# One pipeline for the experts and the output projection, with residual tiles fetched from two queues

## The diff under test

- The output projection uses the buffers, PSUM banks and order of the expert stage: heads are loaded into `XG`, transposed by `rows_in` four tiles ahead, split by ScalarE (leading) and VectorE (low), and multiplied in the same four banks.
- All loops are unrolled; GpSimd's and VectorE's small copies of indices and gates are gone.
- Ten residual buffers: tiles 0 to 9 are loaded by SyncE before the expert stage, the later ones by ScalarE's queue. The first four heads tiles are loaded during the last eight expert tiles.
- `Wo` is split in the middle of the expert stage, the leading part by ScalarE.
- The lists for the gathers are taken at the start of the last attention step instead of its end, and the first expert weights are converted before the first tiles are split.

The core of the diff (buffers, semaphores and most removed lines left out; the removed ones are in the functions above):

```diff
...
+            def load_residual(t):
+                sp.dma_start(FX[t % XS_AHEAD][:], x_f[t * P:(t + 1) * P, :]).then_inc(fx_in[t % XS_AHEAD], 16)
+
+            def load_heads(t):
+                sp.wait_ge(xg_read, NJ + t + 1)
+                sp.dma_start(XG[t % 4], ao_d[t * P:(t + 1) * P, :]).then_inc(fa_in[t % 4], 16)
+
+            for t in range(XS_AHEAD):
+                load_residual(t)
+            for j in range(NJ):
+                sp.wait_ge(yg_made, j + 5)
+                sp.dma_start(y_d[j * P:(j + 1) * P, :], YG[j % 2]).then_inc(y_out[j % 2], 16)
+                if j >= NJ - 8 and j < NJ - 4:
+                    load_heads(j - NJ + 8)
+
+            for t in range(NT):
+                if t + 4 < NT:
+                    load_heads(t + 4)
+                sp.wait_ge(fo_made, t + 1)
+                sp.dma_start(out_f[t * P:(t + 1) * P, :], FO[t % FS][:]).then_inc(out_out[t % FS], 16)
...
+            for j in range(NJ):
+                pool.wait_ge(xg_read, j + 1)
+                pool.sem_inc(passed, 1)
+                pool.indirect_dma_start(
+                    out=XG[j % 4], out_offset=None, in_=xn_d,
+                    in_offset=bass.IndirectOffsetOnAxis(ap=TLI[:, j:j + 1], axis=0)).then_inc(xg_in[j % 4], 16)
 
             pool.wait_ge(posi_made, 1)
             for k in range(2):
                 pool.wait_ge(y_out[k], 16 * (NJ // 2 + 1))
...
+            for t in range(NT):
+                pool.wait_ge(z_made, t + 1)
+                pool.sem_inc(passed, 1)
+                for m in range(TOPK):
+                    pool.indirect_dma_start(
+                        out=FY[t % FS][m][:], out_offset=None, in_=y_d,
+                        in_offset=bass.IndirectOffsetOnAxis(ap=posi[:, t, m:m + 1], axis=0)).then_inc(fy_in[t % FS], 16)
...
+            def rows_in(j):
+
+                k = j % 4
+                if j < NJ:
+                    pe.wait_ge(xg_in[k], 16 * (j // 4 + 1))
+                else:
+                    pe.wait_ge(fa_in[k], 16 * ((j - NJ) // 4 + 1))
+                if j >= 4:
+                    pe.wait_ge(xgt_made, j - 3)
                 for c in range(NC):
                     last = tr(TB[k][:, c * P:(c + 1) * P], XG[k][:, c * P:(c + 1) * P])
                 last.then_inc(xg_read, 1)
...
+            def out_project(t):
+                k = t % 4
+                pe.wait_ge(xgt_made, NJ + t + 1)
+                if t < 4:
+                    pe.wait_ge(yg_made, NJ + t + 1)
+                else:
+                    pe.wait_ge(sg_made, t - 3)
+                for c in range(NC):
+                    pe.matmul(YB[k][:], XGTH[k][:, c, :], WOH[:, c, :], start=c == 0, stop=False)
+                    pe.matmul(YB[k][:], XGTH[k][:, c, :], WOL[:, c, :], start=False, stop=False)
+                    last = pe.matmul(YB[k][:], XGTL[k][:, c, :], WOH[:, c, :], start=False, stop=c == NC - 1)
+                last.then_inc(s_full, 1)
+
+            for j in range(4):
+                rows_in(j)
             pe.wait_ge(l_made, NG * 8)
             pe.wait_ge(ao_made, NG)
...
+            for j in range(NJ):
+                expert(j)
+                rows_in(j + 4)
             pe.wait_ge(wo_made, 2)
...
+            for t in range(NT):
+                out_project(t)
+                if t + 4 < NT:
+                    rows_in(NJ + t + 4)
...
+            def leading_columns(j):
+                act.wait_ge(xg_read, j + 5)
+                act.activation(XGTH[j % 4][:].rearrange("p c t -> p (c t)"), TB[j % 4][:], ACT.Copy).then_inc(xgh_made, 1)
 
             for e in range(E):
...
                 if e == 0:
                     act.wait_ge(dp_in, 16 * NC)
                     act.wait_ge(ao_made, NG)
                 act.activation(DPHv[:, :, :, e, :], DPv[:, :, :, e, :], ACT.Copy).then_inc(dph_made, 1)
...
+                if e == 0:
+                    leading_columns(0)
+                    leading_columns(1)
+                if e in (1, 2):
+                    leading_columns(e + 1)
+            for j in range(4, NJ + 4):
+                if j == NJ // 2:
+                    act.wait_ge(wo_in, 16)
+                    act.activation(WOH[:], WOR[:], ACT.Copy).then_inc(wo_made, 1)
+                leading_columns(j)
+            def load_residual(t):
+                act.dma_start(FX[t % XS_AHEAD][:], x_f[t * P:(t + 1) * P, :]).then_inc(fx_in[t % XS_AHEAD], 16)
+
+            for t in range(NT):
+                if t + 4 < NT:
+                    leading_columns(NJ + t + 4)
+                if t >= 2 and t - 2 + XS_AHEAD < NT:
+                    act.wait_ge(fo_made, t - 1)
+                    load_residual(t - 2 + XS_AHEAD)
+                act.wait_ge(z_made, FS + t + 1)
+                act.activation(FO[t % FS][:], FO[t % FS][:], ACT.Silu).then_inc(g_made, 1)
...
+                if g == NG - 1:
+                    take_lists()
                 if now:
                     inverse_sums(g)
                 if ahead:
@@ -1604,8 +1584,6 @@
                         row_choices()
                         row_offsets()
                         row_places()
-                    if h == H - 1:
-                        take_lists()
...
+            def low_columns(j):
+
+                dve.wait_ge(xgh_made, j + 1)
+                dve.tensor_tensor(XGTL[j % 4][:].rearrange("p c t -> p (c t)"), TB[j % 4][:],
+                                  XGTH[j % 4][:].bitcast(F32).rearrange("p c t -> p (c t)"),
                                   op=ALU.subtract).then_inc(xgt_made, 1)
 
...
+            def gated(j):
+                dve.wait_ge(y_full, j + 1)
+                dve.wait_ge(y_out[j % 2], 16 * (j // 2 + 1))
+                dve.tensor_scalar(YG[j % 2], YB[j % 4][:], GL[:, j:j + 1], None, ALU.mult).then_inc(yg_made, 1)
 
             for e in range(E):
...
                 dve.wait_ge(dph_made, e + 1)
                 dve.tensor_tensor(DPLv[:, :, :, e, :], DPv[:, :, :, e, :], DPHv[:, :, :, e, :].bitcast(F32),
                                   op=ALU.subtract).then_inc(dpl_made, 1)
...
+                if e in (0, 1):
+                    low_columns(2 * e)
+                    low_columns(2 * e + 1)
+            for j in range(NJ):
+                if j == NJ // 2:
+                    dve.wait_ge(wo_made, 1)
+                    dve.tensor_tensor(WOL[:], WOR[:], WOH[:].bitcast(F32), op=ALU.subtract).then_inc(wo_made, 1)
+                gated(j)
+                low_columns(j + 4)
+
+            def mixed(t):
+
+                dve.wait_ge(fy_in[t % FS], 32 * (t // FS + 1))
+                dve.wait_ge(out_out[t % FS], 16 * (t // FS + 1))
+                dve.tensor_tensor(FO[t % FS][:], FY[t % FS][0][:], FY[t % FS][1][:], op=ALU.add).then_inc(z_made, 1)
+
+            def finished(t):
+
+                fo = FO[t % FS][:]
+                dve.wait_ge(g_made, t + 1)
+                dve.wait_ge(s_full, t + 1)
+                dve.tensor_tensor(fo, fo, YB[t % 4][:], op=ALU.mult).then_inc(sg_made, 1)
+                dve.wait_ge(sg_made, t + 1)
+                dve.wait_ge(fx_in[t % XS_AHEAD], 16 * (t // XS_AHEAD + 1))
+                dve.tensor_tensor(fo, fo, FX[t % XS_AHEAD][:], op=ALU.add).then_inc(fo_made, 1)
+
+            mixed(0)
+            for t in range(NT):
+                if t + 4 < NT:
+                    low_columns(NJ + t + 4)
+                if t + 1 < NT:
+                    mixed(t + 1)
+                finished(t)
```

More of the change, by code:

```diff
@@ L30 @@
 FS = 4
+XS_AHEAD = 10
 WCOLS = QC + 2 * KC + E
@@ L130, in build @@
         rows_f = keep("rows_f", [P, NJ + 2 * E + 3])
-        WT = keep("WT", [P, NC, C])
+        spreads = ExitStack()
+        WT = spreads.enter_context(nc.sbuf_tensor("WT", [P, NC, C], F32))
+        spreads.close()
+        WOH = keep("WOH", [P, NC, C], F32R)
         LG = keep("LG", [P, 2, NI, E])
@@ L239, in build @@
         eji = rb("eji", [P, NJ], I32)
-        AOL = rb("AOL", [P, NI, C])
+        last_heads = ExitStack()
+        AOL = last_heads.enter_context(nc.sbuf_tensor("AOL", [P, NI, C], F32))
+        last_heads.close()
+        WOL = rb("WOL", [P, NC, C], F32R)
         XG = [rb(f"XG{k}", [P, C])[:] for k in range(4)]
@@ L246, in build @@
         GL = rb("GL", [P, NJ])
-        GI = [rb(f"GI{k}", [P, 1], I32) for k in range(4)]
-        GG = [rb(f"GG{k}", [P, 1]) for k in range(4)]
         assert top[0] <= proj_end
-        keep("rest_of_proj", [P, (proj_end - top[0]) // 4])
+        FX = [keep(f"FX{k}", [P, C]) for k in range((proj_end - top[0]) // (4 * C))]
+        keep("rest_of_proj", [P, (proj_end - top[0]) % (4 * C) // 4])
         maskN = sb("maskN", [P, P], BF16)
@@ L324, in build @@
         WOR = AOL
-        WOH = keep("WOH", [P, NC, C], F32R)
-        WOL = keep("WOL", [P, NC, C], F32R)
-        FI = [[keep(f"FI{k}{m}", [P, 1], I32) for m in range(TOPK)] for k in range(FS)]
         FY = [[keep(f"FY{k}{m}", [P, C]) for m in range(TOPK)] for k in range(FS)]
[L329 to L332, removed]
```

(100 more changed lines are left out.)

## The computation

```python
x = L0_attn_x
xn = _layernorm(x, axis=-1)
s = _L0_attn_ref(xn, L0_attn_Wq, L0_attn_Wk, L0_attn_Wv, L0_attn_Wo, L0_attn_head_scales)   # ends in: out @ Wo
g = _silu(_L0_ffn_ref(xn, L0_ffn_gate_w, L0_ffn_W, L0_ffn_atoms, L0_ffn_expert_atom_weights,
                      L0_ffn_importance, L0_ffn_mask_idx))                                   # top 2 of 8 experts
x = x + s * g
```

## The kernel as it stood

| what | before |
|---|---|
| median of 3 runs | 1160.76 us (1152.47 to 1164.94) |
| the profiled execution | 1160.62 us, span 1158.8 us |
| busy over the span: TensorE, VectorE, ScalarE, GpSimd | 88%, 68%, 52%, 43% |
| 850 to 900 us (experts): TensorE, VectorE, DMA share | 50.00 us, 22.77 us, 0.49 |
| 1060 to 1080 us (projection): TensorE, VectorE, DMA share | 20.00 us, 19.59 us, 1.02 |
| 1100 to 1120 us (projection): TensorE, VectorE, DMA share | 18.02 us, 16.96 us, 1.01 |
| last scaled expert tile written by VectorE | starts at 1030.00 us |

### Profiler output for the unedited kernel

How to read it: one execution, slowest core, us unless ns; L and a number is a source line. 1 busy time by engine, 2 the same in 40 slices (tenths; PEclk the granted TensorE clock), 3 DMA queues, 4 the chain that set the end, 5 groups by cost and what they waited for, 6 DMA issues and landing times.

```text
span 1158.8 us, 21261 instructions
## 1 busy us (share of the span) xinstructions
PE 1024.3 (88%) x6600; PEld 852.9 (74%) x6601; DVE 791.1 (68%) x1796; ACT 598.1 (52%) x1707; POOL 498.9 (43%) x547
## 2 busy tenths in 40 slices
PE   2777989989988988988888999988999999988998
PEld 2756777867877777777777788776888888866776
DVE  3594777766786786787787686758444444448888
ACT  2133887877766667576667788746111111102221
POOL 2042262352384374365365352417333333226663
PEclk9778999998999999999999999977999999989999
DMA  8101251241231132113112121434544454459997
GB/s 256 64 1 55 73 92 74 93 91 60 70 39 21 38 39 40 38 34 44 39 21 48 30 19 45 194 130 143 179 160 160 156 163 155 152 171 315 371 353 294
DMA packets 66410, 130.97 MB, mean 113 GB/s; under 512 B 13944, under 2 KB 23352, under 8 KB 65624
## 3 DMA queue, kind: packets, MB, share of 16 engines
q1 hardware_dynamic: 48752, 93.68, 26.1%
q0 software_dynamic: 17584, 36.33, 11.6%
HBM read 76.67 MB, written 53.31 MB: 112 GB/s over the span
## 4 chain that ended last, share of the span: by engine, by line
PE 47%; DVE 22%; ACT 16%; DMA 6%; issue 5%; POOL 2%; SPq 0%; POOLq 0%; DVEq 0%; ACTq 0%
PE O L836 5%; DVE PT L1407 5%; ACT PT L1123 5%; PE sg L1017 4%; PE sg L1016 4%; PE sg L1018 4%; PE work L711 4%; ACT GT L1134 4%; PE work L728 4%; DVE NM L1388 3%; PE cb L711 3%; PE work L729 3%; PE work L730 3%; DMA FY<-y_d,FI 3%; ACT CTS L1142 2%
## 5 line engine op out<-in xcount | busy, mean ns | idle before, releaser
L1123 ACT ACTIVATE PT<-sg,NM 128x512 f32<-128x512 f32 (+3 forms) x256 | 135.3, 539 | 165.1 <-DVE NM L1388 162.7
L836 PE MATMUL O<-V,CTS 128*128 128x64 f32 x1280 | 171.5, 274 | 0.0
L836 PEld LDWEIGHTS O<-V,CTS 128*128 128x128 f32 x1280 | 164.2, 196 | 2.5
L1407 DVE SCALAR_TENSOR_TENSOR PT<-GT,RR,PT 128x512 f32<-128x512 f32 (+3 forms) x256 | 163.4, 659 | 2.3
L615 POOL TENSOR_SCALAR KG<-KRX,onehot 24x512 fp32r<-24x512 f32 x64 | 112.6, 1759 | 91.9 <-PE sg L814 91.6
L1134 ACT ACTIVATE GT<-sg,NMG 128x512 f32<-128x512 f32 (+3 forms) x256 | 137.1, 549 | 4.7 <-PE sg L814 3.6
L1388 DVE TENSOR_REDUCE NM<-sg 128x1 f32<-128x512 f32 (+3 forms) x256 | 115.8, 473 | 28.6 <-PE sg L799 26.6
L598 POOL TENSOR_TENSOR rstd<-veps,mhalf 128x1 f32<-128x1 f32 x32 | 22.2, 694 | 229.3 <-DVE veps L1296 229.3
L711 PE MATMUL cb<-ident,PT 128*128 128x128 f32 x640 | 106.6, 283 | 8.6 <-DVE PT L1407 8.2
L797 PE MATMUL sg<-K,QT 128*128 128x512 f32 (+3 forms) x256 | 103.5, 405 | 11.9 <-ACT PT L1123 9.4
L1142 ACT ACTIVATE CTS<-cb 128x384 f32<-128x384 f32 (+1 forms) x192 | 105.4, 550 | 10.7 <-PE cb L711 10.7
(11 more groups left out here) (244 smaller groups left out, 2597.5 us busy)
## 6 DMA issues: line engine op xcount, KB each, us to landing
y_d<-YG SPq DMA_DIRECT2D x72, 256.0 KB, 2.0
xn_d<-XN SPq DMA_DIRECT2D x32, 256.0 KB
upd_d<-DP SPq DMA_DIRECT2D x16, 512.0 KB
DP<-upd_d SPq DMA_DIRECT2D x4, 2048.0 KB, 10.5
FA<-ao_d SPq DMA_DIRECT2D x32, 256.0 KB, 5.5
FX<-in_L_attn_x SPq DMA_DIRECT2D x32, 256.0 KB, 5.1
out<-FO SPq DMA_DIRECT2D x32, 256.0 KB, 4.6
X<-in_L_attn_x SPq DMA_DIRECT2D x28, 256.0 KB, 3.2
```

Of the source, the lines that this page charges most:

```text
L836: last = pe.matmul(O[:, i, :], CTS[:, g % 2, o:o + P], V[:, n % 3, j, h // REP, :], start=j == 0, stop=j == i)
L1123: act.activation(PT[g % 2][:, OFF[i]:OFF[i] + w], SG[bank][:, at_:at_ + w], ACT.Exp, bias=NM[:, g % 2, i:i + 1], accum_out=LS[:, g % 2, 0, ...
L1407: dve.scalar_tensor_tensor(PT[g % 2][:, cols], GT[:, g % 2, cols], RR[:, g % 2, i:i + 1], PT[g % 2][:, cols], ALU.mult, ALU.add).then_inc( ...
```

## Measured

New time over old: 1.1241, so slower.

| | before | changed kernel |
|---|---|---|
| median | 1162.85 us (4 runs, 1152.47 to 1169.57) | 1306.16 us (4 runs, 1303.93 to 1308.45) |
| ratio to before | | 1.1241, 95% interval 1.1153 to 1.133: slower |
| span of the profiled execution | 1158.8 us | 1306.4 us |

The direction was forecast, the size was not: 1306 us lies above the range of 1222 to 1290.

A forecast was written before the change was run, and what follows sets the result against it. Heads-load latency in every projection tile was the bound: first tile at 1037 us, 27 turns of 8.1 add 219, last four tiles 9, final store 3: 1268. A shorter latency gave 1235, so 1258 was predicted, range 1222 to 1290.

The forecast's parts named there:

- The forecast of the mechanism: Projection stage: tile t waits for a load issued after tile t-1 is finished, so transfer latency enters every tile; DMA stops limiting.
- the turn: Projection stage, one tile's loop of load, transposes, passes and hand-overs: 8.1 us, where a tile took about 3.8; 27 turns.
- the load with the store ahead of it: Projection stage, per turn: heads load 3.2 us at light traffic, about 0.7 behind the store ahead of it.
- the four transposes: TensorE's transposes of the loaded heads tile, per turn of the projection stage: 0.44 us.
- the five passes of VectorE and ScalarE: Projection stage, per turn: ScalarE's pass 0.63 us, low columns 0.69, sum 0.69, product 0.68, residual 0.71.
- hand-overs: Projection stage, waits passed between engines in each turn: 0.4 us.
- the starting point: Start of the projection stage: the first tile should be finished at about 1037 us.
- expected gains: Start of the expert stage: earlier row lists, first weight conversion no longer behind the gather, and hand-overs: 5 us of gain.
- shading the sum: Projection stage: load latency may be nearer the 2.0 us of expert-stage stores, giving 1235 us, so 1258 was taken.
- the case in which the loads stay ahead: Projection stage: TensorE's expert pace of 3.3 us a tile carries on, 1140 us; faster by over 1% had chance 0.05.

## Looking back

### Why the prediction was right in direction and wrong in size

**The main cause.** SyncE issues the heads load of the tile four ahead only after it has waited for the tile before the present one to be finished, and VectorE splits that loaded tile before it finishes the present one. A transfer's full latency, and all that follows it, thereby stands in every tile: the kernel went from 1162.9 to 1306.2 us, and 144.9 us of the 147.6 between the two profiles lie in the output projection, from its first finished tile to its last. Loading the heads seven tiles ahead and nothing else took the changed kernel from 1306.2 to 1140.5 us, this stretch from 255.0 to 100.3 us, and a tile from 9.06 to 3.37 us. That the loop has two halves, one in SyncE's order and one in VectorE's and ScalarE's, showed when these two engines finished the present tile first: 1208.4 us and 5.51 us a tile, since TensorE's order (transposes ahead of the next projection) still closed a loop over two tiles.

**The forecast of the mechanism held.** It was read from the program's order and said that four buffers would no longer cover the load, that the DMA engines would stop being full (share 1.02 before, 0.45 to 0.51 in the stretches from 1060 to 1250 us after), and that the loop repeats 27 times. It does.

**The step that failed: the turn was sized 8.1 us and took 9.06.** Over 27 turns that is 26 us. Term by term, on the average of the 27 turns:
- the load with the store ahead of it was put at 3.9 us, 3.2 for a load in light traffic and 0.7 for the store's bytes; issue to landing took 4.35, 0.45 more. The sum left out that GpSimd issues two gathers at about the same time: while the load was under way the DMA engines moved about 1.04 MB, four transfers of 256 KB and not two. That the gathers are what lengthened it is argued from these amounts; no run moved them away;
- the four transposes were put at 0.44 us, their time in the expert stage where TensorE never rests, and took 1.0, 0.6 more. Between turns TensorE rests for 3.7 us. In 18 of the 27 turns the transposes took 1.11 to 1.13 us, at a granted clock of 0.50 (1.2 GHz) in the seven that were read; in eight they took 0.67 to 0.72, six of these at 1.00 (2.4 GHz), two at 0.85 and 0.90. So the clock is only a part of the 0.6 us;
- the five passes of VectorE and ScalarE were put at 3.4 us. Each is as long as forecast (0.61 for the copy, 0.68 to 0.70 for the others), but two of them start before their forerunner ends, and together they take 3.2, 0.2 less;
- hand-overs were put at 0.4 us; with the store's issue on SyncE, 0.34, which the sum did not name, they take 0.5.

**A second step: the starting point.** The first tile was to be done at 1037 us and was at 1048.9. Of these 12 us, which any sum for the stage carries along, 7.8 are the attention stage, whose end lay at 762 to 785 us in six profiled executions, five of them with the same program up to there, so none of it need be an effect of the change. It goes with the granted clock from 400 to 700 us: 0.93 to 0.95 where it ended at 785.3, 1.00 where it ended at 762.3. Without these 7.8 us the profiled execution would still have been above the range. The other 4 us were expected gains that came out smaller. Nearly half of that: the way from the last head to the first scaled expert tile became 3.2 us shorter, not 5. It did so in every variant (22.7 us each time, 25.9 before); the earlier lists and the new order of the weight splits act in this stretch, but neither was tried alone.

**A third step: shading the sum.** The terms gave 1268 us, and the forecast went down to 1258 on the thought that a load might take the 2.0 us of a store. A load never took less than 2.9 us in the stage. The terms left out or put too low (the store's issue, the gathers, the transposes after a wait) pointed up, and so the range should have reached further up. From the 1268 us of the sum, 26 us for the turns and 12 for the starting point lead to the 1306 measured.

**What the rest of the change is worth.** With the loads seven ahead, the kernel with all other parts of the change took 0.9882 of the time before (interval 0.9765 to 0.9999), which does not settle that it is faster: 11.5 us of the difference in its profile is attention that ended earlier. Behind attention the stretches add up to 366.2 us against 381.3 before: 3.2 us at the experts' start, 3.1 between experts and first tile, 9.8 in the projection stage, less 1.0 in the experts. In that stage the DMA engines are full (share 1.03, 391 GB/s from 1060 to 1080 us), as before, and TensorE was busy for all of these 20 us (16.3 of the 20 before them), while VectorE is no longer near its limit (16.1 of 20 us busy instead of 19.6). Which of the two full ones sets the pace, and how much of the 9.8 us is due to the loads moved into the expert stage and how much to the passes, was not tried. The forecast had priced the case in which the loads stay ahead at 1140 us, with 3.3 us a tile. This variant is that case, with 3.37 us a tile; that its median is 1140.5 is partly luck, as its four runs lie between 1133.5 and 1150.7.

**What the residual queue is worth.** With the later residual tiles back on SyncE, a turn took 9.95 us instead of 9.06: SyncE's issue of one more transfer, 0.43 us, lands on the path, and the heads load behind it takes 4.75 us instead of 4.35 (one run). The Trainium skill, "DMA: Bandwidth & Descriptors", section "Issuing engines are not separate DMA queues", says that spreading transfers over engines saves only the sequencer's issue time. The traces bear out the issue time, which mattered here because SyncE stood in the loop; whether the second queue adds bandwidth no run here shows, since the stage was bound by latency.

**The clock.** With every projection computed twice TensorE's granted clock rose from 0.75 to 0.90 (from 1100 to 1150 us) and a turn shortened by 0.19 us only. The Trainium skill, "TensorE: Matmul & The Clock Gate", section "HAM oscillation — how this bites in real kernels", describes a loop that waits for a DMA and starts each turn at the low clock; the traces agree for 18 of 27 turns (transposes 1.11 to 1.13 us after the wait; in the turn that begins at 1147.4 us the granted clock was 0.50 behind the wait and 1.00, which is 2.4 GHz, from 1156.0 us), not for the eight with 0.67 to 0.72, and show that little was to be won there: 0.19 us of a turn of 9.06.

### What to carry to other kernels

When one in-order queue both stores results and loads inputs, follow the load from its issue to its first use and ask which finished result stands before the issue: the true depth of prefetch is the number of tiles that are finished between the issue and that first use, not the number of buffers. Here four buffers were there and the depth was one tile; a later index in the load made it four. If a loop of latency is found, size it with issue times, with every transfer that is issued at the same point of the turn, and with TensorE's work as it runs after a wait, and do not shade the sum toward the shortest transfer in the trace.

### What had not been expected of the hardware

A load of 256 KB took a median of 4.3 us with the DMA engines half idle on the average (share 0.47), little less than the 5.5 us of the same load before with the engines full, while the stores beside it fell from 4.6 to 2.0. The average misleads: the four transfers of the turn's bunch move while the load is under way, at a share of 0.76. A residual load that ScalarE issued outside the bunch took 2.6 us in the median. For a transfer of this size the Trainium skill, "DMA: Bandwidth & Descriptors", section "Anatomy of one DMA", gives a fit for GpSimd's path, by which 256 KB would take 2.6 us (an estimate). The stores lie below that, the residual loads at it, the heads loads far above; the gathers, the only ones on GpSimd's path, took 4.5 us in the same bunch.

The order within the bunch seems to count. In 26 of the 27 turns the load took 4.1 us or more (5.35 in the first), and in one 2.92. In that one GpSimd's first gather was issued 0.47 us ahead of the load and took 0.96 us on GpSimd; in the turn that begins at 1147.4 us it was 0.95 us ahead and took 1.37. While the short load was under way 0.78 MB was moved, the amount of three tiles. With the projection computed twice, one load of 2.94 us had its first gather 0.47 us ahead as well. No run tried this order on purpose.

The same attention program took 762 to 785 us in the profiled executions, a spread of 3%. Comparing stretches of the trace, not totals, was what kept the doubled projection from being read as a gain.
